# Step four of a windowed attention pipeline: second half of fc2 before the second transpose, strided first transpose, softmax division behind the maxima

## The diff under test

In step four the second half of fc2 is issued ahead of the second transpose, and its bank `Fb` takes its turn ahead of `Ta` and `Tb`. The wait for all evacuations at the end of step four goes to the place in step one ahead of fc1. The first transpose writes its columns into PSUM with a stride of 4 (or 3) elements, so that the evacuation to `hT` reads and writes with the row index innermost. On DVE the division of the heads follows the maxima in every step (in step two it did already).

```diff
--- before.py
+++ after.py
@@ -119,7 +119,7 @@
 
     hidden = [f"H{c}" for c in range(8)]
     front = ["T0a", "T0b", "Qa", "Qb", "Ka", "Kb", "Va", "Vb", "T1a", "T1b"]
-    unit = [*hidden, "Pa", "Pb", "Qa", "Qb", "Ka", "Kb", "Fa", "Va", "Vb", "T1a", "T1b", "Ta", "Tb", "Fb"]
+    unit = [*hidden, "Pa", "Pb", "Qa", "Qb", "Ka", "Kb", "Fa", "Va", "Vb", "T1a", "T1b", "Fb", "Ta", "Tb"]
     back = [*((0, x) for x in hidden[:4]), (1, "Pa"), (1, "Pb"), *((0, x) for x in hidden[4:]), (0, "Fa"), (0, "Fb"),
             (1, "Ta"), (1, "Tb"), *((1, x) for x in hidden), (1, "Fa"), (1, "Fb")]
 
@@ -269,6 +269,18 @@
             e.wait_ge(signal, value)
             e.sem_inc(passed[e.engine], 1)
 
+        def wait_past_read(e, s, j, names):
+
+            if j:
+                wait_all_read(e, s, [(j - 1, x) for x in names])
+                return
+            latest = {}
+            for b, n in (inside[(UNITS - 1, x)] for x in names):
+                latest[b] = max(n, latest.get(b, 0))
+            for b, n in latest.items():
+                e.wait_ge(gb_free[b], s * n_inside[b] + (n_before[b] + n + 2 - n_inside[b]))
+            e.sem_inc(passed[e.engine], 1)
+
         def wait_all_read(e, s, keys):
 
             latest = {}
@@ -463,8 +475,8 @@
 
                 bank, free = wait_filled(act, s, key)
                 t, n = half * HALVES[0], HALVES[half]
-                dst = hT[:].rearrange("p (w j) -> p j w", j=WS)[:, t:t + n]
-                src = bank[:, 0:n * TOK].rearrange("p (j w) -> p j w", j=n)
+                dst = hT[:].rearrange("p (w j) -> p w j", j=WS)[:, :, t:t + n]
+                src = bank[:, 0:n * TOK].rearrange("p (w j) -> p w j", j=n)
                 nc.scalar.activation(dst, src, ACT.Identity, bias=b1[:, 0:1], scale=g1[:, 0:1]).then_inc(free, 1)
 
             def norm2_out(s, key, half):
@@ -712,16 +724,14 @@
                         dve.wait_ge(pv_full, group + 1)
                         shift_rows((g + 1) % GROUPS, group + 1)
                         turn_heads(group)
-                        if g != 1:
-                            divide_heads((g - 1) % GROUPS, group, oT[(j if g else j - 1) % 2])
                         if g == 1:
                             residual(s, (j,), past, u4 + (j - 1), s * (2 * MOVED) + (STORED + MOVED * ((j - 1) // BUFS)))
                         maxima((g + 2) % GROUPS, group + 2)
+                        divide_heads((g - 1) % GROUPS, group, oT[(j if g else j - 1) % 2])
                         if g == 0:
                             dve.wait_ge(x_in[nxt], s * (2 * MOVED) + MOVED * (1 + (j + 2) // BUFS))
                             layernorm_stats(0, X[nxt], u4 + (j + 3))
                         if g == 1:
-                            divide_heads(0, group, oT[j % 2])
                             layernorm_stats(1, X2[past], u4 + (j + 1))
                         if g == 2:
                             dve.wait_ge(x2_biased, u4 + (j + 1))
@@ -769,7 +779,7 @@
                 for half, x in enumerate("ab"):
                     bank, full = wait_bank(pe, s, (*key[:-1], key[-1] + x))
                     for i in range(HALVES[half]):
-                        last = nc.tensor.transpose(bank[:, i * TOK:(i + 1) * TOK],
+                        last = nc.tensor.transpose(bank[:, i:i + HALVES[half] * TOK:HALVES[half]],
                                                    xn1[:, slot_of(half * HALVES[0] + i), :], perm[half][:])
                     last.then_inc(full, 1)
 
@@ -918,6 +928,7 @@
                         turn_maxima((g + 1) % GROUPS)
                         weigh_values(j if g else j - 1, (g - 1) % GROUPS, group)
                         if g == 0:
+                            wait_past_read(pe, s, j, ("Va", "Vb", "T1a", "T1b", "Ta", "Tb"))
                             fc1(s, (j,), (0, 1))
                         if g == 1:
                             pe.wait_ge(edge_moved, s * UNITS + (j + 1))
@@ -938,13 +949,13 @@
                         if g == 2:
                             values(s, j)
                         if g == 3:
+                            fc2(s, (j,), 1)
                             pe.wait_ge(normed[1], s * UNITS + (j + 1))
                             turn_rows(s, (j,))
-                            fc2(s, (j,), 1)
-                            wait_all_read(pe, s, [(j, x) for x in ("Va", "Vb", "T1a", "T1b", "Ta", "Tb")])
             pe.wait_ge(pv_read, LAST + 1)
             pe.wait_ge(shift_set, LAST + 1)
             weigh_values(UNITS - 1, GROUPS - 1, LAST)
+            wait_all_read(pe, NS - 1, [(UNITS - 1, x) for x in ("Ta", "Tb")])
             fc1(0, ("back", 0), range(4))
             pe.wait_ge(edge_moved, NS * UNITS + 1)
             project_heads(0, ("back", 1), 1)
```

## What the kernel has to compute

```python
B, H, W, C = (32, 56, 56, 128)
WS, SS, NH = (7, 3, 16)              # window 7x7 (N = 49 tokens), shift 3, 16 heads of 8
h = _layernorm(x, norm1_g, norm1_b)
h = jnp.roll(h, shift=(-SS, -SS), axis=(1, 2))
hw = h.reshape(B, H // WS, WS, W // WS, WS, C).transpose(0, 1, 3, 2, 4, 5).reshape(-1, N, C)
qkv = hw @ qkv_w + qkv_b
...
attn = jnp.einsum('bhnd,bhmd->bhnm', q * SCALE, k)
attn = attn + bias[None]
attn = attn.reshape(B, NW, NH, N, N) + MASK[None, :, None]
attn = jax.nn.softmax(attn.reshape(-1, NH, N, N), axis=-1)
ow = jnp.einsum('bhnm,bhmd->bhnd', attn, v)
ow = ow.transpose(0, 2, 1, 3).reshape(-1, N, C)
ow = ow @ proj_w + proj_b
...
x = shortcut + h
m = _layernorm(xt, norm2_g, norm2_b)
m = jax.nn.gelu(m @ fc1_w + fc1_b, approximate=False)
m = m @ fc2_w + fc2_b
xt = xt + m
```

## The kernel as it stood

| | |
|---|---|
| time, median of 3 | 4818.58 us (4816.1 to 4831.81) |
| the profiled execution | 4792.65 us, span 4790.8 us, granted clock 0.978 |
| PE busy | 4294.2 us (90%) |
| DVE busy | 3930.6 us (82%) |
| ACT busy | 3063.2 us (64%) |
| POOL busy | 2369.5 us (49%) |
| chain that ended last, by engine | DVE 39%, PE 30%, issue 19%, ACT 9% |
| ACT `hT` (L468), 448 and 336 columns | 1157 and 926 ns each |
| ACT `h2T` (L473), 448 and 336 columns | 698 and 642 ns each |
| steps four, one, two, three of one unit, from the start of the scores (L839) | at 2401.67, 2410.36, 2419.52, 2427.10, and 2436.54 the next four |
| step one of that unit: `PV` turned (L650), then the maxima (L634) | 2413.80 for 0.64 us; 2416.09 for 1.85 us |
| idle of DVE ahead of the biased scores of the step after it | 0.49 us |

### Its profile

How to read it: one execution, slowest core, us unless ns; L and a number is a source line. 1 busy time by engine, 2 the same in 40 slices (tenths; PEclk the granted TensorE clock), 3 DMA queues, 4 the chain that set the end, 5 groups by cost and what they waited for, 6 DMA issues and landing times.

```text
span 4790.8 us, 211382 instructions
## 1 busy us (share of the span) xinstructions
PE 4294.2 (90%) x88985; PEld 3209.4 (67%) x88985; DVE 3930.6 (82%) x9702; ACT 3063.2 (64%) x4390; POOL 2369.5 (49%) x2336
## 2 busy tenths in 40 slices
PE   3998989989899998999999899999999989899898
PEld 0666666666676666666766666666666666666676
DVE  3787878888888888888888888888887878888886
ACT  0666666666666666666666666666766666666665
POOL 1544544545554554554554455454554545455454
PEclk9999999999999999999999999999999999999999
DMA  1000010010000101001001000100100000100110
GB/s 53 13 26 27 23 27 23 26 26 25 25 23 26 27 23 27 26 23 27 26 23 26 23 26 23 27 26 24 28 24 25 26 26 23 27 26 23 27 26 26
DMA packets 50799, 123.30 MB, mean 26 GB/s; under 512 B 19194, under 2 KB 20314, under 8 KB 49450
## 3 DMA queue, kind: packets, MB, share of 16 engines
q1 hardware_dynamic: 45586, 107.88, 8.4%
q10 hardware_dynamic: 4234, 1.22, 0.1%
HBM read 57.36 MB, written 51.69 MB: 23 GB/s over the span
## 4 chain that ended last, share of the span: by engine, by line
DVE 39%; PE 30%; issue 19%; ACT 9%; ACTq 1%; DVEq 0%; POOL 0%; DMA 0%; POOLq 0%
DVE probs L625 11%; PE GB L877 10%; DVE mneg L634 10%; PE GB L885 9%; PE AT L843 7%; ACT hT L468 5%; DVE stats L611 3%; DVE X L682 3%; ACT L510 3%; DVE by_query L650 2%; PE AT L839 2%; DVE divided L664 2%; DVE oT L670 2%; DVE shift L643 2%; DVE moments L615 2%
## 5 line engine op out<-in xcount | busy, mean ns | idle before, releaser
L503 ACT ACTIVATE probs<-probs 113x784 f32<-113x784 f32 x1024 | 877.8, 857 | 1079.6 <-DVE probs L625 1067.7
L415 POOL TENSOR_TENSOR rstd<-vareps,minus_half 112x7 f32<-112x7 f32 x259 | 389.1, 1502 | 2325.7 <-DVE vareps L618 2325.4
L418 POOL TENSOR_SCALAR xn<-X,moments,rstd 112x128 f32<-112x128 f32 x1813 | 1430.0, 806 | 54.9 <-POOL rstd L415 54.9
L625 DVE TENSOR_TENSOR probs<-AT,bias 113x784 f32<-113x784 f32 x1024 | 949.0, 968 | 299.8 <-PE AT L843 297.6
L634 DVE TENSOR_REDUCE mneg<-AT 113x16 bf16<-113x784 f32 x1028 | 934.6, 950 | 54.4 <-DVE X L682 28.2
L885 PE MATMUL GB<-w,gT 128*112 128x128 f32 x7280 | 917.4, 287 | 33.7 <-ACT hT L468 27.1
L885 PEld LDWEIGHTS GB<-w,gT 128*112 128x112 f32 x7280 | 865.7, 187 | 76.7 <-ACT hT L468 54.1
L877 PE MATMUL GB<-h2T,w 128*128 128x448 f32 (+1 forms) x2080 | 806.8, 523 | 57.2 <-ACT gT L510 56.4
L510 ACT ACTIVATE gT<-GB,bias 128x448 f32<-128x448 f32 (+1 forms) x1040 | 577.6, 587 | 75.6 <-PE GB L877 55.8
L877 PEld LDWEIGHTS GB<-h2T,w 128*128 128x128 f32 x2080 | 371.6, 193 | 339.7 <-ACT gT L510 163.3
L843 PE MATMUL AT<-qs,ks 32*113 32x98 f32 x16384 | 492.4, 255 | 0.0
(11 more groups left out here) (62 smaller groups left out, 5240.5 us busy)
## 6 DMA issues: line engine op xcount, KB each, us to landing
X<-in_x SPq DMA_DIRECT2D x262, 112.0 KB
out_dram<-X SPq DMA_DIRECT2D x256, 112.0 KB
X<-in_x SPq DMA_DIRECT2D x262, 84.0 KB
out_dram<-X SPq DMA_DIRECT2D x256, 84.0 KB
first_hot<-k_hot SPq DMA_DIRECT2D x2, 1200.5 KB
vb<-k_hot SPq DMA_DIRECT2D x2, 384.5 KB
w<-in_L_conv_fc_w ACTq DMA_DIRECT2D x2, 256.0 KB
bias_scratch<-vb SPq DMA_DIRECT2D x2, 150.1 KB, 2.7
```

The lines of the kernel that those rows point to most:

```text
L418: last = pool.tensor_scalar(dst[:, t, :], src[:, t, :], moments[i][:, t, 0:1], rstd[i][:, t:t + 1], ALU.subtract, ALU.mult)
L503: nc.scalar.activation(tile, tile, ACT.Exp).then_inc(probs_ready, 1)
L625: dve.tensor_tensor(probs[g % 2][0:ROWS_USED, strips, cols].rearrange("p r (w c) -> p r w c", c=PAIR), AT[0:ROWS_USED, strips, cols].rearr ...
```

## Expected

Step four was taken as bound by the chain biased scores, exp, two evacuations to hT, then PE. Waits 96, plus step three 13, less step one 20, gave 89 us saved: 4818.58 to 4730 us, range 4690 to 4780.

## Timing with the edit

The changed kernel takes 4625.12 us (4622.47 to 4627.28, 4 runs), against 4819.6 us for the kernel before beside it.

A forecast was written before the change was run, and what follows sets the result against it.

The forecast's parts named there:

- PE's two waits for `hT` in step four: Step four on PE: waits of 0.57 and 0.21 us vanish with fc2 first, all on the path, 96 us saved.
- the division: DVE, division behind the maxima: step three gains 0.1 us a unit, 13 us; step one loses 20 us.
- Steps one and two: Loss forecast for step one only: DVE pauses some 0.4 us for the maxima's scores, 0.1 to 0.2 us a unit, 20 us.
- The way to a slower kernel that had been named: Strided writes lengthen the first transpose past its 0.38 us reserve, DVE's pauses return: 50 us slower, 4870 us; chance of slower 0.06.
- the fast evacuation: Evacuation to hT in step four: brings nothing more behind the new order, since nothing waits for it any longer.

## Looking back

### Why the prediction was too small

**What it got right.** It said that PE's two waits for `hT` in step four (0.57 us in the second transpose, 0.21 us ahead of fc2's second half, together 96 us) lie on the path and vanish when fc2 goes first. They did, and the new order of step four is the main cause of the gain: alone it made the kernel 2.4% faster (4651.2 against 4767.4 us beside it). The change without it took 4694.6 us, 70 us more than the whole change, where the change without the faster evacuation took 9 us more and without the division 33 us more; these were not run side by side with the whole change.

**The term that was mis-sized: step four.** The prediction put it at the length of the waits, 96 us. From biased scores to biased scores (the start of DVE's bias addition in one step and in the next) step four became 1.23 us a unit shorter in the median, which is 157 us over 128 units, and the clock came on top. Both hold time that a list of waits doesn't show:

- From the maxima's scores to the next scores PE takes 3.85 us instead of 5.05, that is 1.20 us less, where the waits were 0.78. Seven transposes in one run took 0.84 us, in two runs (four, a wait, three) 0.60 + 0.51 = 1.11 us; the other 0.15 us is the joint behind fc2, where the transpose now starts 0.16 us before fc2's modelled end. In this kernel a run that was interrupted cost its start and end again. By the Trainium skill, page "TensorE: Matmul & The Clock Gate", section "Step-by-step: what each phase is for", the drain of one matmul overlaps the fill of the next when they follow back to back, and a single one cannot hide its drain. The trace agrees, with 0.27 us for one break.
- The clock. In the kernel before, the granted clock stood at 0.5 (1.2 GHz; low clock from here on) for 217 us in all, 116 of them in step four behind these waits, and fc2's 24 matmuls then took 4.54 us instead of 2.87. After, it is 146 us in all and 14 in step four. At half speed a stretch costs at most half its length, so this is worth up to 35 us between the two traces. That half is what it costs in step four: 25 steps four of the kernel before with 85 us of low clock among them took 42 us more than 25 medians. Three runs tie the low clock of step four to the waits: with the order alone it was 3 us, with only the evacuation to `hT` made faster it was 0, and with only the division moved, which leaves both waits, it was 124. How much the whole kernel gains by it varies, as the clock also falls elsewhere: with the order alone it fell for 135 us in step one, against 89 us before. What exactly PE must do in such a stretch for the clock to fall was not tried.

**The second term that was mis-sized: the division.** It was said to win 0.1 us a unit in step three and to lose more in step one, 7 us in all, since DVE would be busy to 3.86 us behind the end of the maxima's scores. The mechanism was right, and the biased scores follow DVE's work without a gap, but they come 3.72 us behind them, because DVE's instructions overlap at their edges. Together with an earlier start of the maxima's scores, 0.14 us, step three is 0.41 us shorter from biased scores to biased scores. Steps one and two are 0.10 and 0.08 us longer in the median, 23 us, where about 20 were expected. In place of a net loss of 7 us this is a gain of 0.23 us a unit, 29 us by the medians.

**What was given back.** The medians of the four steps sum to 1.47 us less a unit, 188 us over 128 units, and the clock to another 35 at most, but the sums differ by 168 us only (the spans by 170; the measured medians by 194, of which the end of this text speaks). Some 50 us are lost in single units, mostly in the first unit of each turn of the loop: its step three is 2.8 us longer than the median in the kernel after, 0.1 us longer before. The timeline of such a unit shows PE stopped amid the weighted values for nothing that the profile names (so in all 16 turns), and DVE's two products of the division taking 2.39 us instead of 0.46 (in 6 of the 16):

```profile
2384.49 0.25 PE L867 MATMUL PV<-probs,vb 113*32 113x49 f32 x2 [1.29 <-issue]
...
2391.59 2.39 DVE L676 TENSOR_TENSOR divided<-by_query,inv 128x112 f32<-128x112 f32 x2
```

The same shows where the division alone made the kernel 0.6% slower (ratio 1.0063; 4804.5 against 4767.4 us) though the median of step three was half a microsecond shorter: PE still stood waiting for `hT` in step four, low clock grew from 217 to 252 us, and step three of the loop's first unit got 2.7 us longer than its median, from 0.1. With fc2 first, the same edit brings about 25 us.

The pause is not the division's own. All four traces in which the division stands behind the maxima have it in step three of the first unit, 16 times in 16 turns. The two with fc2 first and the division ahead of the maxima have it in step one of the fifth unit instead, again 16 times. The kernel before and the one with only the faster evacuation have none amid the weighted values, but in the latter DVE's two products took 2.4 us in step three of the first unit in 15 of 16 turns. So its place goes with the order of the instructions. What stops the engines there was not tried.

**What was said of the fast evacuation.** That it would bring nothing behind the new order, since nothing waits for it any longer, was right: with the old evacuation put back, all four steps keep their medians within 0.01 us, at 4633.7 us. Alone, in the old order, it brought 2.0% (4674.2 against 4767.4 us). Order and evacuation are two cures for one wait: both together, without the division, brought 2.6% (ratio 0.9739; 4658.3 against 4778.4 us), hardly more than the order alone. The way to a slower kernel that had been named, strided writes into PSUM that lengthen the first transpose, did not come: 268 ns a matmul before and after.

### What to carry to other kernels

A wait in the middle of a PE stream can be worth more than its length: count the restart of the stream (0.27 us for one break here) and look in the rows whether the granted clock falls behind it. When two edits cure the same wait, as order and evacuation do here, expect the better of them and not the sum. An edit that loses alone (the division, 0.6% slower) should be judged again once the others are in, and by the medians of the steps as well as by the time: here it won about 0.35 us a unit both alone and behind the new order, and what ate it up alone was more low clock and a pause once a turn.

### What the runs showed of the hardware that was not expected

- The evacuation to `hT` takes 790 and 680 ns when it writes runs of 4 or 3 neighbouring fp32 values, and took 1157 and 926 ns when each value lay 28 bytes from the last. Both read PSUM in order, so the difference lies in the writes to SBUF. The Trainium skill, page "SBUF — State Buffer", section "Door 1: The DMA port swizzle (why `[64,N]` ≈ `[32,N]`)", says in a note on SBUF that accesses within the same 16 bytes run at full bandwidth and that each crossing costs; the direction agrees.
- Writing a transpose with a stride of 4 or 3 fp32 values into PSUM cost PE nothing: 116.5 us for 910 matmuls before, 116.7 us after, 268 ns each. The same note of the Trainium skill's page "SBUF — State Buffer" says that any non-contiguous access to PSUM slows matmuls considerably; here the measurement decides against it.
- At the start of 15 of the 16 turns of the loop PE stands still for about 2 us for nothing that the profile shows, and all 97 us of low clock of step one lie in that unit. In one such place of the kernel after, the granted clock was 0.5 from 2360.8 to 2367.6, and four matmuls that take 0.34 us elsewhere took 0.51:

```profile
2360.96 0.51 PE L849 MATMUL AT<-shift,select 32*128 32x392 bf16 x4 [2.37 <-issue]
2361.24 1.73 PE L853 MATMUL AT<-qs,ks 32*113 32x98 f32 x32
```

- The kernel before took 4819.6, 4767.4 and 4778.4 us in three groups of runs, a spread of 1.1%, so ratios of different groups that differ by less than that don't order two kernels by themselves. Its time goes with its granted clock: over the 16 executions that have both on record it went from 4755 us at 0.985 to 4793 us at 0.978 and 0.980, about 5 us for each 0.001. That is probably also where the 24 us lie by which the measured gain (194 us) exceeds that of the traces (170 us); for the four runs beside the changed kernel no clock is on record, so this is not shown. In its one run at 0.984 the kernel before took 4761 us, 136 us more than the changed kernel at the same clock.
